# Eight-core tower: first loads from two queues, attention reordered with values turned by copies, taps folded by ScalarE

**Trace summary.** One profiled execution on the slowest core, in us unless ns is written; L12 is line 12 of the kernel. 1 busy time (PEld: TensorE's weight loads), 2 busy tenths in 40 slices (PEclk: granted clock), 3 DMA queues, 4 the chain that ended last, 5 costly groups with the idle time before them and its releaser, 6 DMA issues.

```text
span 184.0 us, 3697 instructions; the slowest of 8 cores (181.7 to 184.0 us)
## 1 busy us (share of the span) xinstructions
PE 175.8 (96%) x1382; PEld 153.8 (84%) x1382; DVE 93.7 (51%) x350; ACT 62.5 (34%) x260; POOL 4.1 (2%) x12
## 2 busy tenths in 40 slices
PE   7899999999989999999999999999899999999994
PEld 5578779987769976979989999999678789989982
DVE  2157445658754795774564676465686622011001
ACT  3022025654121101214645564646312116334420
POOL 3000000000000000000000220000000000000000
PEclk9999669999999999999999999999999999999999
DMA  6999999999999999100069998998800000000000
GB/s 164 239 306 322 342 325 355 328 336 329 350 343 326 344 338 316 48 4 0 0 208 307 293 314 292 355 323 270 300 2 4 2 0 4 0 0 0 4 0 11
DMA packets 6137, 35.89 MB, mean 195 GB/s; under 512 B 676, under 2 KB 1128, under 8 KB 5096
## 3 DMA queue, kind: packets, MB, share of 16 engines
q1 hardware_dynamic: 6120, 35.66, 59.2%
HBM read 35.60 MB, written 0.05 MB: 194 GB/s over the span
## 4 chain that ended last, share of the span: by engine, by line
PE 79%; DVE 12%; DMA 3%; issue 2%; ACT 2%; SPq 0%; DVEq 0%
PE ps L599 22%; PE ps L566 20%; PE ps L602 12%; PE ps L360 8%; DMA shared<-patches_dram 3%; PE ps L400 3%; PE ps L355 2%; PE ps L526 2%; PE ps L436 2%; PE ps L454 1%; PE ps L416 1%; PE ps L492 1%; DVE st L848 1%; DVE gated L1106 1%; DVE xhat L844 1%
## 5 line engine op out<-in xcount | busy, mean ns | idle before, releaser
L566 PE MATMUL ps<-ring,actT 128*68 128x192 f32 x244 | 53.0, 328 | 1.1 <-DVE actT L1114 0.6
L599 PEld LDWEIGHTS ps<-xm,ring 128*128 128x128 f32 x392 | 50.9, 191 | 2.4 <-ACT xm L661 0.7
L599 PE MATMUL ps<-xm,ring 128*128 128x68 f32 x392 | 51.3, 269 | 0.0
L360 PE MATMUL ps<-filler 128*128 128x256 bf16 x249 | 35.7, 293 | 1.7 <-POOL filler L799 1.1
L566 PEld LDWEIGHTS ps<-ring,actT 128*68 128x68 f32 x244 | 29.3, 141 | 4.9 <-DVE actT L1114 1.4
L360 PEld LDWEIGHTS ps<-filler 128*128 128x128 bf16 x249 | 25.1, 105 | 8.1 <-DVE mv L849 1.9
L602 PE MATMUL ps<-xlow,ring 128*128 128x136 f32 x196 | 29.8, 284 | 0.0
L602 PEld LDWEIGHTS ps<-xlow,ring 128*128 128x128 f32 x196 | 26.6, 190 | 0.5
L743 ACT ACTIVATE gate<-ps,bias_of 128x68 f32<-128x68 f32 x65 | 16.0, 315 | 23.8 <-PE ps L602 23.7
L1138 DVE SCALAR_TENSOR_TENSOR h<-ps,cw,h 68x192 f32<-68x192 f32 x22 | 9.0, 409 | 26.2 <-PE ps L566 26.2
L743 ACT ACTIVATE lin<-ps,bias_of 128x68 f32<-128x68 f32 x65 | 16.2, 335 | 0.0
(11 more groups left out here) (190 smaller groups left out, 154.1 us busy)
## 6 DMA issues: line engine op xcount, KB each, us to landing
ring<-W_dram SPq DMA_DIRECT2D x24, 864.0 KB, 22.5
ring<-W_dram SPq DMA_DIRECT2D x8, 1152.0 KB, 7.9
p_l<-p_l_dram SPq DMA_DIRECT2D x1, 955.0 KB, 10.1
p_l<-p_l_dram SPq DMA_DIRECT2D x1, 905.0 KB, 28.4
shared<-patches_dram SPq DMA_DIRECT2D x2, 390.0 KB, 4.3
p_l<-p_l_dram SPq DMA_DIRECT2D x1, 595.0 KB, 8.4
ring<-W_dram SPq DMA_DIRECT2D x1, 576.0 KB, 20.6
p_m<-p_m_dram SPq DMA_DIRECT2D x1, 572.0 KB, 9.5
```

Of the source, the lines that this page charges most:

```text
L360: pe.matmul(ps[:, bank, 0:256], filler[:, 0:128], filler[:, :], start=True, stop=True)
L566: last = pe.matmul(y_of(L, e), actT[:, U % ACT_BUFS, k * T:(k + 1) * T], wd[k], start=(b == 0), stop=(b == m["down"] - 1))
L599: pe.matmul(hid[:, i * T:(i + 1) * T], wu[i], xm[:, :], start=(i == 0), stop=False)
```

**Starting point.**

| | before |
|---|---|
| median of 3 runs | 185.75 us |
| the profiled execution's own time | 185.78 us |
| its span (slowest core) | 184.0 us |
| spans of the 8 cores | 181.7 to 184.0 us |
| granted TensorE clock of the cores | 0.980 to 0.991 |
| TensorE busy | 175.8 us (96%) |
| VectorE busy | 93.7 us (51%) |
| ScalarE busy | 62.5 us (34%) |
| GpSimd busy | 4.1 us (2%) |
| DMA | 35.89 MB, 195 GB/s mean |

**Reference program.**

```python
h = patches @ W.T + b;  h = concat([cls_tok, h])
# layers 0 and 2: attention
q = rope(x @ wq.T + bq); k = rope(x @ wk.T + bk); v = x @ wv.T + bv
h = h + softmax(q @ k.T * HD**-0.5) @ v @ wo.T + bo
# layer 3: depthwise taps, then a pointwise product per head
dw = conv1d(x, dw_w, taps=9, groups=192)
pw = einsum('bhil,hoi->bhol', dw, pw_w) + pw_b      # then used as logits of a 9-tap softmax
```

**Patch.** The patches are issued by rows 0 to 63 from SyncE and by rows 64 to 127 from ScalarE, each in two transfers. The class token and the bias row move into a pack of two rows (`p_first`), issued by ScalarE; the 0/1 matrix `spread` is gone. In the attention TensorE adds the two parts of the rotation as it turns them; the values are projected straight to features on partitions, copied by ScalarE once for every head of the chunk (`vT`), and turned to (head, key) rows. The probabilities of all 68 tokens meet the values of each image in products of 68 columns, of which each image's own 17 are read. Orders, banks and semaphores are set anew by chunk. ScalarE folds the taps during units 10 to 14 of layer 2's mixture.

```diff
-    "p_tok": [("ind", 128, T), ("tokb", 128, D), ("ident", 128, 128)],
+    "p_first": [("ind", 2, T), ("tokb", 2, D)],
+    "p_tok": [("ident", 128, 128)],
...
-    "p_m0": [("spread", T, IMAGES * HK), ("own_head", HK, KC), ("wo0", 97, CH * D), ("gw0", 128, 2 * 16),
+    "p_m0": [("own_head", HK, KC), ("wo0", 97, CH * D), ("gw0", 128, 2 * 16),
...
 # SyncE
-                sp.dma_start(patches[:, f * half:(f + 1) * half, :],
-                             A["patches"][:, f * half:(f + 1) * half, :]).then_inc(patches_in[f], 16)
+                sp.dma_start(patches[0:64, f * half:(f + 1) * half, :],
+                             A["patches"][0:64, f * half:(f + 1) * half, :]).then_inc(patches_in[f], 16)
...
 # TensorE, tokens
-                        pe.wait_ge(patches_in[c // (IN_CH // 2)], 16)
+                        pe.wait_ge(patches_in[c // (IN_CH // 2)], 2 * 16)
...
-                pe.matmul(o, V["ind"], V["tokb"], start=False, stop=True).then_inc(tok_psum, 1)
+                pe.matmul(o, V["ind"][0:2, :], V["tokb"][0:2, :], start=False, stop=True).then_inc(tok_psum, 1)
...
 # TensorE, attention
                 project(ps[0:T, 2, 0:D], xT, wqkv, D, 2 * D, k_psum)
                 project(ps[0:T, 1, 0:D], xT, wqkv, 0, D, q_psum)
-                project(ps[0:T, 3, 0:D], xT, wqkv, 2 * D, 3 * D, v_psum)
-
-                def spread_values(c, images):
-
-                    for i in images:
-                        last = pe.matmul(ps[0:HK, c, i * KC:(i + 1) * KC], v3("spread", IMAGES)[0:T, i, :],
-                                         vtok[0:T, c * KC:(c + 1) * KC], start=True, stop=True)
-                    if images[-1] == IMAGES - 1:
-                        last.then_inc(vspread_psum, 1)
-
+
+                def project_values(c):
+
+                    for d in range(CH):
+                        last = pe.matmul(ps[0:KC, V_BANKS[c], 0:T], wqkv[0:KC + d, d, 2 * D + c * KC:2 * D + (c + 1) * KC],
+                                         xT[0:KC + d, d, :], start=(d == 0), stop=(d == CH - 1))
+                    last.then_inc(v_psum, 1)
+
+                def turn_rotated(bank, at, c, ready):
+
+                    for part in range(2):
+                        last = pe.matmul(ps[0:KC, bank, 0:T], rope[:, part, at + c * KC:at + (c + 1) * KC], ident[:, 0:T],
+                                         start=(part == 0), stop=(part == 1))
+                    last.then_inc(ready, 1)
+
+                def spread_values(c):
+
+                    for i in range(IMAGES):
+                        last = flip(ps[0:HK, c, i * KC:(i + 1) * KC], vT[0:KC, c, i * HK:(i + 1) * HK], KC)
+                    last.then_inc(vspread_psum, 1)
+
+                project_values(0)
                 pe.wait_ge(k_rope_ready, a + 1)
                 for c in range(CH):
-                    last = flip(ps[0:KC, 5, c * T:(c + 1) * T], qk[0:T, D + c * KC:D + (c + 1) * KC])
-                last.then_inc(kT_psum, 1)
-                keep_busy(5, G_BANK)
+                    turn_rotated(KT_BANKS[c], D, c, kT_psum)
                 pe.wait_ge(q_rope_ready, a + 1)
                 for c in range(CH):
-                    flip(ps[0:KC, 4, c * T:(c + 1) * T], qk[0:T, c * KC:(c + 1) * KC]).then_inc(qT_psum, 1)
-                pe.wait_ge(v_ready, a + 1)
+                    turn_rotated(QT_BANKS[c], 0, c, qT_psum)
+                project_values(1)
                 pe.wait_ge(packed["p_m0"], 16)
-                spread_values(0, range(IMAGES))
                 for c in range(CH):
                     pe.wait_ge(qT_ready, CH * a + c + 1)
                     pe.wait_ge(kmask_ready, CH * a + c + 1)
@@ -437,27 +449,42 @@
                                          kmask[0:KC, c * HPC:(c + 1) * HPC, i * SEQ:(i + 1) * SEQ],
                                          start=(i == 0), stop=(i == IMAGES - 1))
                     last.then_inc(s_psum, 1)
-                spread_values(1, range(0, 2))
-                for c in range(CH):
+                for c in range(CH):
+                    pe.wait_ge(v_ready, CH * a + c + 1)
+                    spread_values(c)
                     pe.wait_ge(p_ready, CH * a + c + 1)
                     flip(ps[0:HK, PT_BANKS[c], 0:T],
                          prob[0:T, c * HPC:(c + 1) * HPC, :].rearrange("p h k -> p (h k)")).then_inc(pT_psum, 1)
-                    if c == 0:
-                        spread_values(1, range(2, IMAGES))
-                for c in range(CH):
-                    pe.wait_ge(vspread_ready, CH * a + c + 1)
+                add_stream(ps[0:T, ATT_BANK, 0:D], n)
+
+                def row_sums(c):
+
                     pe.wait_ge(pT_ready, CH * a + c + 1)
                     pe.matmul(ps[0:KC, SUM_BANKS[c], 0:T], V["own_head"][0:HK, :], p_t[0:HK, c, :],
                               start=True, stop=True).then_inc(sum_psum, 1)
-                    for i in range(IMAGES):
-                        at = c * T + i * SEQ
-                        last = pe.matmul(ps[0:KC, 0, at:at + SEQ], vspread[0:HK, c, i * KC:(i + 1) * KC],
-                                         p_t[0:HK, c, i * SEQ:(i + 1) * SEQ], start=True, stop=True)
-                last.then_inc(oT_psum, 1)
-                add_stream(ps[0:T, ATT_BANK, 0:D], n)
-                keep_busy(2, 2)
-                pe.wait_ge(oT_ready, a + 1)
-                project(ps[0:T, ATT_BANK, 0:D], oT, v3(f"wo{a}", CH), 0, D, proj_psum, start=False)
+
+                def weigh_values(c, images):
+
+                    for i in images:
+                        last = pe.matmul(ps[0:KC, c, i * T:(i + 1) * T], vspread[0:HK, c, i * KC:(i + 1) * KC],
+                                         p_t[0:HK, c, :], start=True, stop=True)
+                    if images[-1] == IMAGES - 1:
+                        last.then_inc(oT_psum, 1)
+
+                row_sums(0)
+                pe.wait_ge(vspread_ready, CH * a + 1)
+                weigh_values(0, range(0, 2))
+                row_sums(1)
+                weigh_values(0, range(2, IMAGES))
+                pe.wait_ge(vspread_ready, CH * a + 2)
+                weigh_values(1, range(IMAGES))
+                keep_busy(1, 2)
+                wo = v3(f"wo{a}", CH)
+                for c in range(CH):
+                    pe.wait_ge(oT_ready, CH * a + c + 1)
+                    last = pe.matmul(ps[0:T, ATT_BANK, 0:D], oT[0:KC + c, c, :], wo[0:KC + c, c, :],
+                                     start=False, stop=(c == CH - 1))
+                last.then_inc(proj_psum, 1)
...
 # ScalarE
-                sc_.wait_ge(v_psum, a + 1)
-                act_(vtok[0:T, :], ps[0:T, 3, 0:D], ACT.Copy).then_inc(v_ready, 1)
-                sc_.wait_ge(qT_psum, CH * (a + 1))
-                for c in range(CH):
-                    act_(own_columns(q_own, c)[0:KC], image_view(ps[0:KC, 4, c * T:(c + 1) * T]),
+
+                def take_values(c):
+
+                    sc_.wait_ge(v_psum, CH * a + c + 1)
+                    shape = [KC, IMAGES, HPC, SEQ]
+                    act_(vT[0:KC, c, :].rearrange("p (i h k) -> p i h k", i=IMAGES, h=HPC),
+                         image_view(ps[0:KC, V_BANKS[c], 0:T]).unsqueeze(2).broadcast_to(shape),
+                         ACT.Copy).then_inc(v_ready, 1)
+
+                take_values(0)
+                for c in range(CH):
+                    sc_.wait_ge(qT_psum, CH * a + c + 1)
+                    act_(own_columns(q_own, c)[0:KC], image_view(ps[0:KC, QT_BANKS[c], 0:T]),
                          ACT.Copy).then_inc(qT_ready, 1)
+                take_values(1)
...
+                    if L == 2 and 0 <= u - FOLD_FROM < TAPS - TAPS_V:
+                        fold_tap(u - FOLD_FROM)
+
+            def fold_tap(k):
+
+                sc_.wait_ge(packed["p_l3"], 16)
+                for c in range(CH):
+                    act_(fold[0:KC, c, k, :], v3("pww", CH)[0:KC, c, :], ACT.Copy,
+                         scale=v3("dww", CH)[0:KC, c, TAPS_V + k:TAPS_V + k + 1]).then_inc(folded, 1)
+
+            half = IN_CH // 2
+            for f in range(2):
+                sc_.dma_start(patches[64:128, f * half:(f + 1) * half, :],
+                              A["patches"][64:128, f * half:(f + 1) * half, :]).then_inc(patches_in[f], 16)
+                if f == 0:
+                    sc_.dma_start(packs["p_first"][0:2, :], A["p_first"][0:2, :]).then_inc(packed["p_first"], 16)
...
 # GpSimd
+            pool.memset(rope[:, :, :], 0.0).then_inc(zeros_set, 1)
...
-            pool.wait_ge(packed["p_l3"], 16)
-            pool.wait_ge(tok_psum, 1)
-            for c in range(CH):
-                shape = [KC, TAPS - TAPS_V, KC]
-                pool.tensor_tensor(fold[0:KC, c, 0:TAPS - TAPS_V, :], v3("pww", CH)[0:KC, c, :].unsqueeze(1).broadcast_to(shape),
-                                   v3("dww", CH)[0:KC, c, TAPS_V:].unsqueeze(2).broadcast_to(shape),
-                                   ALU.mult).then_inc(folded, 1)
...
 # VectorE, attention
-                    link(last)
```

(49 more changed lines are left out.)

**Predicted.** The prediction took TensorE, busy for 96% of the span, to bound the kernel. Start 0.5, attention 1.2, clock 1.0 and folding 0.1 sum to 2.8 us, so 185.75 becomes about 183.0 us, range 180.6 to 185.2 us.

**Effect.** Slower: a run takes 1.2% more time than it did.

The changed kernel takes 188.34 us (median of 4 runs, 187.84 to 188.93), beside 185.81 us for the kernel before (185.64 to 186.93): the ratio is 1.0124, with a 95% interval of 1.0075 to 1.0174. The change made the kernel slower by 1.2%, about 2.5 us. The time given for each kernel is the median of all its executions; the ratios leave out the few that ran in a slower state of the chip.

What follows compares the result with a forecast made beforehand.

Steps and rivals of the forecast that it cites:

- The reordered attention: Both attentions: rotation additions leave VectorE, value spreads run behind the scores, projection starts earlier; 0.6 us each, 1.2 us together.
- The clock behind the attention: After the first attention: denser 68-column output products may keep TensorE's granted clock up; one chance in two, counted 1 us.
- The folding: Folding moved from GpSimd to ScalarE, which has room for ten small products; at most 0.1 us comes back.
- the start: Loading of the patches: two queues issue the same bytes, so the second half lands some 0.5 us earlier.
- The strongest way to a slower time: Fewer fillers put a further half-speed stretch, about 2 us, on the slowest core; attention gains only 1 us; about 186.8 us.

**Why the prediction missed.**

The prediction was 183.0 us, 180.6 to 185.2 us, with 0.09 on slower; the kernel takes 188.34 us, 1.24% over the kernel before.

**The main cause is the first load.** The step that failed is "two queues issue them, so I expect a landing some 0.5 us earlier". With the split load the last patches landed at 8.8 to 9.9 us on the eight cores, instead of 6.8 us on the slowest core before. A second term was missing, and so stood at nothing: what TensorE costs behind a longer wait. On the slowest core of either kernel the first attention began at 17.45 instead of 11.47 us, and 3.0 us of these 6.0 us are the later landing, 3.0 us the slower TensorE behind it. Experiments bear this out: with the load put back on one queue and the rest of the change kept, the patches landed at 6.1 to 7.0 us and the kernel took 182.39 us, 5.9 us less (about 5.1 us by the ratios to the kernel before). With the split load alone the old kernel took 187.72 us against 185.30 us. At least three things are in those 5.9 us. They overlap, as taking them away one at a time saved 2.6, 3.4 and 2.4 us, together more than 5.9 us:

- The half on ScalarE's queue is issued late. A small load of 2 KB, issued between its two, held its second issue back to 2.34 us, where SyncE issued the second half at 1.19 us before. With that small load moved behind them the patches landed at 6.9 to 7.9 us and the kernel took 185.78 us, 2.6 us less than the changed kernel.
- It shares the DMA engines with the constants and weights that SyncE issues right behind its own half. Before, these stood in the same queue behind the patches. With them held back until the patches were there, ScalarE's second transfer took 4.4 to 5.1 instead of 6.5 to 7.4 us, and the kernel took 184.98 us, 3.4 us less. The Trainium skill, "DMA: Bandwidth & Descriptors", has both parts: by "Rules for kernel authors" two transfers to disjoint partition halves use the same 16 DMA engines, so that splitting them doesn't help, and by "Queues, rings and completion order" each DMA engine takes turns between the queues that have work. By that rule ScalarE's half has to let SyncE's later loads in between; the traces agree, with 2 us longer.
- TensorE ran slowly behind the wait. It starts slow in either kernel: the first 14 fillers take 226 ns each, where 17 fillers at full speed take 2.33 us, 137 ns each. Before, it had become fast when the second half of the patches was there. Now it sat idle for 2.57 us on core 1, and then took 2.19 us instead of 1.19 us for the same six instructions and 220 ns for a filler. The 17 fillers ahead of the first attention, which cost nothing before, took 3.74 us and held the attention up. With 36 more fillers in the waits, and the transfers as slow as ever, the kernel took 185.99 us, 2.4 us less by the medians, 1.8 us by the means and 0.9 us by the ratios to the kernel before. The prediction didn't have this step at all; it priced a wait by its length alone. The Trainium skill, "TensorE: Matmul & The Clock Gate", says in "What's actually happening" that the slow clock is the default and that activity lifts it. The trace agrees with both: the first fillers are slow at 226 ns, and with fillers in the wait the 17 behind it took 2.33 us instead of 3.81 us on TensorE's timeline of core 1.

**The reordered attention was right, and under-sized.** The prediction counted 0.6 us for each. The second attention, with the norm behind it, went from 12.66 to 11.90 us: 0.76 us. The first, with one queue, took 23.51 - 11.83 = 11.68 us from projection to the fillers behind the norm, where a core of the kernel before whose clock stayed up there took 23.85 - 11.40 = 12.45 us: 0.77 us.

**The clock behind the attention was right.** The prediction gave denser work one chance in two to keep the clock up and counted 1 us for it. In the kernel before a core's mean clock was under 0.995 in 121 of 144 cases; with the load on one queue and 68-column output products in none of 32; with products of 17 columns put back in 38 of 64, and the kernel took 183.31 instead of 182.39 us. The stage from the first projection to the fillers behind the norm took 26.77 - 11.47 = 15.30 us on the slowest core before, so that one long fall cost 15.30 - 12.45 = 2.85 us there, and not the 2 us that the prediction had. What the clock gave the whole kernel is less sure, as the slowest core isn't always one with a long fall: of the 2.9 us gained with one queue, some 1.5 us are the two attentions, which leaves about 1.4 us for it. That is an estimate.

**The folding was right**: 52.69 us after and 52.72 us before for the stage that holds it, in which ScalarE's ten products of 379 ns found room. The prediction had 0.1 us at most.

**The sum.** Without the start the prediction had 1.2 + 1.0 + 0.1 = 2.3 us; measured with the load on one queue it was 185.30 - 182.39 = 2.9 us. The start was expected to give 0.5 us and took 5.9 us. 2.9 - 5.9 = -3.0 us is the changed kernel's 188.34 us against 185.30 us; the loss of 2.5 us is against the 185.81 us measured beside it. The strongest way to a slower time that the prediction named, a further stretch at half speed for want of fillers, is not what happened: with the load on one queue no core's mean clock fell under 0.995 in 32 cases. Fillers did bear on the slower time, but at the start, where TensorE idled in the longer wait.

What stays open: why one core comes out of a wait slow and another doesn't. With the small load moved behind the patches, cores 1 and 7 got their patches at 7.55 and 7.86 us, and began the first attention at 12.35 and 15.14 us, though both had done the six products ahead of the wait in 1.19 us. Nor was a version tried that has both halves on SyncE's queue, so the cost of the smaller transfers by themselves isn't known.

**What to carry to other kernels.**

Splitting one urgent load over two queues doesn't bring its bytes sooner when one of these queues goes on to other loads: those then run beside the urgent one instead of behind it. If a second queue issues part of it all the same, its urgent part must be issued first there, ahead of any small load. Price a longer wait of TensorE with what its work will cost behind it as well as with its length, and give it fillers in the wait. Wider products that cost hardly more time, here 68 columns instead of 17 (1.36 us instead of 1.28 us for all of them in an attention), can hold the clock up; the granted clock of all cores over several runs shows it better than the time of one. At the start of a kernel go by durations and not by the recorded clock.

**What was new about the hardware.**

- The recorded granted clock can miss a slow start. From 14 to 16 us core 1 of the changed kernel has 1.00 and core 3 has 0.50, and the same fillers take 421 ns on both (273 ns is the median before). The Trainium skill, "TensorE: Matmul & The Clock Gate", warns in "Seeing it yourself" that the clock's trace events have been seen to be unreliable; the traces agree.
- A filler queue that is free at full speed is a cost at half speed: 17 fillers took 3.74 us where VectorE's norm needs about 2.2 us (8.41 to 10.64 us in the chain of the kernel before). With the load on one queue the same 17 took 2.3 us and held nothing up.
- A DMA's issue took longer when both queues issued patches at once: SyncE's two patch issues took 545 and 567 ns on core 1, where they took 391 and 409 ns before. A second queue in use is not enough for that: with the patches whole on SyncE's queue and only the two rows issued by ScalarE at the same time, they took 387 and 408 ns. ScalarE's issue of the two rows took 0.50 us there, 0.95 us between its patch issues and 0.73 us behind both. Why isn't shown.
